# A gated cross-attention block with FFN: passes written out, GpSimd's bias additions moved, the first layer norm chain moved ahead of the last output tiles

## What was changed

The loops over the two passes are unrolled on every engine. `bo` is added by GpSimd after group 0 has accumulated into a tile, so VectorE waits for the addition from group 1 on. `b3` is no longer added to `acc`, but to the 128x512 residual tiles that the second FFN product loads; the sync engine's queue stores the tiles of `acc`. The first layer norm's variances, roots and first four normalised tiles come ahead of the last key/value evacuation (pass 0) or of the last two output tiles (pass 1), and the opening's evacuations run on without them.

```diff
 # SyncE
-            with sp.Fori(0, PASSES) as q:
+            for q in range(PASSES):
...
+                if q > 0:
+                    sp.wait_ge(resid_ready, q * F2N)
+                    alone(sp)
+                sp.dma_start(bias_row[:, :], bo).then_inc(brow_in, 16)
...
-                sp.wait_ge(bias_added, q * (2 * TILES) + TILES)
+                sp.wait_ge(w_ready, w_at(q, GROUPS - 1, W_G))
                 alone(sp)
                 sp.dma_start(bias_row[:, :], b3).then_inc(brow_in, 16)
...
+                load_w12(0)
+                for t in range(TILES):
+                    sp.wait_ge(o_free, q * (2 * ST_PASS) + (GROUPS - 1) * (2 * TILES) + (2 * t + 2 + CREDIT))
+                    alone(sp)
+                    sp.dma_start(x1_tiles[q, t], acc[:, t, :]).then_inc(x1_stored, 16)
+                load_w3a(0)
+                with sp.Fori(1, FC) as f:
+                    load_w12(f)
+                    load_w3a(f)
 # GpSimd
-                for t in range(TILES):
-                    pool.wait_ge(norm_ready[t % 2], q * TILES + (which * TILES // 2 + t // 2 + 1))
-                    nc.gpsimd.tensor_tensor(acc[:, t, :], acc[:, t, :], bias_row[:, :], ALU.add)\
-                        .then_inc(bias_added, 1)
-                    if which == 1:
-                        pool.wait_ge(bias_added, q * (2 * TILES) + (TILES + t + 1))
-                        alone(pool)
-                        pool.dma_start(x1_tiles[q, t], acc[:, t, :]).then_inc(x1_stored, 16)
+            def add_b3(q, n):
+                s, half = n % RES, n // TILES
+                pool.wait_ge(resid_in[s], q * (16 * in_slot[s]) + (16 * (n // RES) + 16))
+                alone(pool)
+                nc.gpsimd.tensor_tensor(resid[:, s, :], resid[:, s, :], bias_row[:, half * HALF:(half + 1) * HALF],
+                                        ALU.add).then_inc(resid_ready, 1)
...
-                add_bias(q, 0)
+                scale_row(q, 0)
+                for t in range(TILES):
+                    pool.wait_ge(o_free, q * (2 * ST_PASS) + (2 * t + 2 + CREDIT))
+                    nc.gpsimd.tensor_tensor(acc[:, t, :], acc[:, t, :], bias_row[:, :], ALU.add)\
+                        .then_inc(bias_added, 1)
                 for u in range(2):
                     split_w12_lo(q, 0, u)
-                add_bias(q, 1)
+                scale_row(q, 1)
...
-                for n in range(TILES + LOADS):
+                for n in range(F2N):
+                    add_b3(q, n)
 # ScalarE
-                        root(q, 0)
-                        first_items_hi(q, 0, 3)
-                        normalise_tokens(q, 0, 0)
-                        first_items_hi(q, 3, 5)
-                        normalise_tokens(q, 0, 2)
-                        first_items_hi(q, 8, 9)
+                        first_items_hi(q, 0, 17)
...
-                    act.wait_ge(w_ready, 5 * t // 4 + 2)
+                    act.wait_ge(w_ready, t + 2)
...
+                for t in range(TILES - 3, TILES):
+                    moments(q, t)
                 act.wait_ge(half_over, q * LOADS + LOADS)
                 alone(act)
-                act.wait_ge(w_ready, KVJ - 4)
+                act.wait_ge(w_ready, KVJ - 5)
...
-                for t in range(TILES - 3, TILES):
-                    moments(q, t)
+                root(q, 0)
+                normalise_tokens(q, 0, 0)
+                normalise_tokens(q, 0, 2)
                 groups(act, step, stream)
 # VectorE
+            def first_norm(q):
+                variances(q, 0)
+                inverse_roots(q, 0)
+                normalise_odd_tokens(q, 1)
+                normalise_odd_tokens(q, 3)
+
+            for s in range(KV_RING):
+                dve.wait_ge(w_ready, KVJ - KV_RING + (s + 1))
+                dve.wait_ge(kv_stored[s], 16 * (KVJ // KV_RING - 1))
+                evacuate_kv(KVJ - KV_RING + s, s)
+                if s == KV_RING - 2:
+                    first_norm(0)
...
-                        variances(q, 0)
-                        first_items_lo(q, 0, 1)
-                        inverse_roots(q, 0)
-                        first_items_lo(q, 1, 2)
-                        normalise_odd_tokens(q, 1)
-                        first_items_lo(q, 3, 5)
-                        normalise_odd_tokens(q, 3)
-                        first_items_lo(q, 8, 9)
+                        first_items_lo(q, 0, 17)
                         normalise_odd_tokens(q, 5)
...
-                            if first:
-                                dve.wait_ge(bias_added, q * (2 * TILES) + (t + 1))
+                            if not first:
+                                dve.wait_ge(bias_added, q * TILES + (t + 1))
...
+                    if n == F2N - 2 and q < PASSES - 1:
+                        first_norm(q + 1)
                     dve.wait_ge(t_ready, q * T_PASS + (ST_PASS + n + 1))
-                    dve.wait_ge(resid_in[s], q * (16 * in_slot[s]) + (16 * (n // RES) + 16))
+                    dve.wait_ge(resid_ready, q * F2N + n + 1)
```

More of the change, by code:

```diff
@@ L310, in build @@
         hid_ready = sem("hid_ready")
+        resid_ready = sem("resid_ready")
         hid_hi = sem("hid_hi")
@@ L381, in _, with load_w12 @@
                     spread_bias(q, g, w_at(q, g, 1 + W_CREDIT))
-                sp.wait_ge(bias_added, q * (2 * TILES) + TILES)
+                sp.wait_ge(w_ready, w_at(q, GROUPS - 1, W_G))
                 alone(sp)
                 sp.dma_start(bias_row[:, :], b3).then_inc(brow_in, 16)
-                sp.wait_ge(w_ready, w_at(q, GROUPS - 1, W_G))
-                alone(sp)
-                with sp.Fori(0, FC) as f:
+                def load_w12(f):
                     for u in range(2):
@@ L392, in _, with load_w3a @@
                         sp.dma_start(w12_raw[:, u, :], w12[f + u * FC]).then_inc(w12_in[u], 16)
+                def load_w3a(f):
                     sp.wait_ge(w3_ready, q * FC + f + 1)
@@ L468, in _, with scale_row @@
             pool.wait_ge(tanh_ready, 1)
-            def add_bias(q, which):
+            def scale_row(q, which):
                 pool.wait_ge(brow_in, q * 32 + (16 * which + 16))
@@ L495, in split_w3a_lo @@
                                         ALU.subtract).then_inc(w3_ready, 1)
-            with pool.Fori(0, PASSES) as q:
-                add_bias(q, 0)
+            for q in range(PASSES):
+                scale_row(q, 0)
[3 more added lines that the diff above has]
+                        .then_inc(bias_added, 1)
                 for u in range(2):
                     split_w12_lo(q, 0, u)
-                add_bias(q, 1)
+                scale_row(q, 1)
                 with pool.Fori(0, FC) as f:
                     split_w3a_lo(q, f)
-                for n in range(TILES + LOADS):
+                for n in range(F2N):
+                    add_b3(q, n)
                     if n < FC:
@@ L510, in _ @@
                             .then_inc(w3b_ready[n % 2], 1)
-                    if n >= TILES:
+                    if TILES <= n < TILES + LOADS:
                         pool.wait_ge(t_free, q * T_PASS + (ST_PASS + n + 1 + CREDIT))
@@ L666, in hidden @@
                             transpose_tokens(q, woven[(u, c)])
-            with pe.Fori(0, PASSES) as q:
+            for q in range(PASSES):
                 def step(g):
@@ L851, in hidden_chunk @@
                                      ACT.Copy).then_inc(w3_hi_ready, 1)
-            with act.Fori(0, PASSES) as q:
+            for q in range(PASSES):
                 def step(g):
@@ L911, in _ @@
                         moments(q, t - 3)
+                for t in range(TILES - 3, TILES):
+                    moments(q, t)
                 act.wait_ge(half_over, q * LOADS + LOADS)
                 alone(act)
-                act.wait_ge(w_ready, KVJ - 4)
+                act.wait_ge(w_ready, KVJ - 5)
                 act.dma_start(wq_sb[:, :, :], wq_v[0]).then_inc(wq_in, 16)
-                act.dma_start(bias_row[:, :], bo).then_inc(brow_in, 16)
                 act.dma_start(bqg[:, :], bq[0]).then_inc(kvg_in, 16)
@@ L987, in _ @@
                               .rearrange("p c n -> p (c n)"), s)
[L988 to L991, removed]
             def token_stats(t):
@@ L1110, in softmax @@
                         .then_inc(probs_ready, 1)
+            def first_norm(q):
[9 more added lines that the diff above has]
+                    first_norm(0)
             dve.wait_ge(tanh_ready, 1)
-            with dve.Fori(0, PASSES) as q:
+            for q in range(PASSES):
                 def step(g):
```

## What the kernel has to compute

```python
def reference(x, ctx, g_xattn, g_ffn, Wq, bq, Wkv, bkv, Wo, bo, w12, b12, w3, b3):
    # x (4, 512, 1024), ctx (4, 64, 1024), 32 heads on 8 key/value groups, HDIM 128
    q = (layernorm(x) @ Wq + bq).reshape(B, L, NKV, G, HDIM)
    k, v = split(ctx @ Wkv + bkv)                       # (B, 64, NKV, HDIM) each
    attn = softmax(einsum('blkgd,bmkd->bkglm', q, k) / sqrt(HDIM))
    o = einsum('bkglm,bmkd->blkgd', attn, v).reshape(B, L, NHEAD * HDIM)
    x = x + tanh(g_xattn[0]) * (o @ Wo + bo)
    x1, x2 = split(layernorm(x) @ w12.T + b12)          # 1024 each
    return x + tanh(g_ffn[0]) * ((silu(x1) * x2) @ w3.T + b3)
```

## Where the time went without the edit

| what | value |
|---|---|
| measured, median of 3 (range) | 1637.67 us (1635.78 to 1638.81) |
| span of the profiled execution | 1634.4 us |
| PE busy | 1595.9 us (98%) |
| DVE (VectorE) busy | 894.2 us (55%) |
| ACT (ScalarE) busy | 482.4 us (30%) |
| POOL (GpSimd) busy | 189.1 us (12%) |
| granted clock of PE, 848 to 856 us | 0.79 |
| PE busy in 848 to 856 us | 5.81 of 8.00 us |
| granted clock of PE, 856 to 870 us | 1.00 |

### Its profile

How to read it: one execution, slowest core, us unless ns; L and a number is a source line. 1 busy time by engine, 2 the same in 40 slices (tenths; PEclk the granted TensorE clock), 3 DMA queues, 4 the chain that set the end, 5 groups by cost and what they waited for, 6 DMA issues and landing times.

```text
span 1634.4 us, 26202 instructions
## 1 busy us (share of the span) xinstructions
PE 1595.9 (98%) x9376; PEld 1346.1 (82%) x9376; DVE 894.2 (55%) x1758; ACT 482.4 (30%) x830; POOL 189.1 (12%) x116
## 2 busy tenths in 40 slices
PE   7999999999999899999999999999999998999998
PEld 7878888888888788888877898798798787888886
DVE  7877666666666952221137666666666686222211
ACT  3623223223223443231164313313313335222200
POOL 5700000000000430002022000000000025000110
PEclk9999999999999999999999999999999999999999
DMA  9433023023021031112554203203113003111142
GB/s 323 154 144 113 7 106 112 6 106 112 6 106 46 31 137 48 48 64 87 178 179 159 81 33 112 73 39 112 67 46 112 29 17 136 64 64 64 46 141 78
DMA packets 53995, 146.67 MB, mean 90 GB/s; under 512 B 7408, under 2 KB 11696, under 8 KB 53936
## 3 DMA queue, kind: packets, MB, share of 16 engines
q1 hardware_dynamic: 46096, 121.53, 21.1%
q10 hardware_dynamic: 4768, 13.90, 2.4%
q0 software_dynamic: 3072, 10.49, 1.6%
HBM read 126.99 MB, written 18.91 MB: 89 GB/s over the span
## 4 chain that ended last, share of the span: by engine, by line
PE 93%; DVE 3%; issue 2%; ACT 1%; DMA 0%; DVEq 0%; ACTq 0%; SPq 0%
PE ps_s L526 11%; PE ps_s L528 11%; PE ps_s L527 11%; PE ps_o L526 10%; PE ps_o L528 10%; PE ps_o L527 10%; PE ps_t L528 4%; PE ps_t L527 4%; PE ps_t L526 4%; PE ps_w L579 3%; PE ps_s L571 3%; PE ps_w L571 3%; PE ps_t L579 3%; PE ps_t L632 2%; DVE xt_lo L1047 1%
## 5 line engine op out<-in xcount | busy, mean ns | idle before, releaser
L526 PE MATMUL ps_s<-work_hi,xt_hi 128*128 128x256 f32 x1024 | 292.6, 286 | 1.2 <-DVE work_lo L1053 1.2
L528 PE MATMUL ps_s<-work_hi,xt_lo 128*128 128x256 f32 x1024 | 289.7, 283 | 0.0
L527 PE MATMUL ps_s<-work_lo,xt_hi 128*128 128x256 f32 x1024 | 289.6, 283 | 0.0
L1169 DVE SCALAR_TENSOR_TENSOR acc<-ps_o,tanh_g,acc 128x512 f32<-128x512 f32 x256 | 190.8, 747 | 45.5 <-PE ps_o L528 36.6
L526 PE MATMUL ps_o<-work_hi,pt_hi 128*128 128x512 f32 x512 | 211.5, 413 | 0.0
L526 PEld LDWEIGHTS ps_s<-work_hi,xt_hi 128*128 128x128 f32 x1024 | 195.9, 191 | 15.6 <-issue 13.1
L528 PE MATMUL ps_o<-work_hi,pt_lo 128*128 128x512 f32 x512 | 201.1, 393 | 0.0
L527 PE MATMUL ps_o<-work_lo,pt_hi 128*128 128x512 f32 x512 | 200.5, 392 | 0.0
L527 PEld LDWEIGHTS ps_s<-work_lo,xt_hi 128*128 128x128 f32 x1024 | 196.1, 192 | 2.5
L528 PEld LDWEIGHTS ps_s<-work_hi,xt_lo 128*128 128x128 f32 x1024 | 196.1, 191 | 0.0
L1090 DVE TENSOR_TENSOR probs<-ps_s,sbias 128x256 f32<-128x256 f32 x128 | 54.3, 424 | 201.9 <-PE ps_s L528 201.8
(11 more groups left out here) (119 smaller groups left out, 3027.3 us busy)
## 6 DMA issues: line engine op xcount, KB each, us to landing
wo_sb<-wo SPq DMA_DIRECT2D x32, 1024.0 KB, 5.2
wq_sb<-wq_t SPq DMA_DIRECT2D x14, 2048.0 KB, 7.5
w_raw<-w SPq DMA_DIRECT2D x32, 512.0 KB, 4.0
wkv_sb<-wkv SPq DMA_DIRECT2D x16, 512.0 KB, 6.4
acc<-x ACTq DMA_DIRECT2D x16, 512.0 KB, 5.3
x_scratch<-acc POOLq DMA_DIRECT2D x16, 512.0 KB, 2.9
w_raw<-w SPq DMA_DIRECT2D x32, 256.0 KB, 2.9
resid<-x_scratch SPq DMA_DIRECT2D x32, 256.0 KB, 2.9
```

The costliest lines, as they stand in the source:

```text
L526: pe.matmul(ps, w_hi_ap, m_hi_ap, start=first, stop=False)
L527: pe.matmul(ps, w_hi_ap, m_lo_ap, start=False, stop=False)
L528: return pe.matmul(ps, w_lo_ap, m_hi_ap, start=False, stop=last)
L1169: nc.vector.scalar_tensor_tensor(out=acc[:, t, cols], in0=ps_o[half][:, :], scalar=tanh_g[:, 0:1], in1=acc[:, t, cols], op0=ALU.mult, op1= ...
```

## A guess before measuring

The prediction took TensorE to bound the kernel, with waiting in four short places to be won. Its terms, 7 + 4 + 5 - 2 = 14 us, took 1637.7 to 1624 us, range 1615 to 1632.

## On the chip

The edit saved 1.5% of the run time.

The kernel after takes 1613.56 us (median of 4 runs, 1613.23 to 1614.42) against 1638.24 us for the kernel before on the same chip: a ratio of 0.9853, 95% interval 0.984 to 0.9866. That is 24.7 us by the medians. The forecast was 1624 us with a range of 1615 to 1632, so the direction was right and the gain about 1.8 times the one forecast (24.7 against 13.7 us).

A forecast was written before the change was run, and what follows sets the result against it.

The forecast's parts named there:

- The bound: Whole kernel: TensorE busy 1595.9 of 1634.4 us; almost all winnable time is waiting in two pass openings and two second layer norms.
- The opening of pass 1: First key product to first score: about 12 us plus latency instead of 17.67, another 2 us behind it; 7 us gained.
- the loop's turn: Opening of pass 1: 2.29 us of issue, which the change takes out.
- the excess of one held normalisation: Opening of pass 1: one normalisation took 2.58 us while GpSimd added biases, against 0.81 us for another.
- The opening of pass 0: Start of pass 0: no loop turn, last key/value evacuation delayed by a microsecond or two; 4 us gained.
- The second layer norms: TensorE waits 3.3 us per pass for transposed tokens' low part; additions and stores leave; 2.5 us per pass, 5 in all.
- The price of the moved additions: Group 0's softmax: eight additions stretch VectorE operations by 1.8 us each, 14 us twice, mostly hidden; 2 us charged.
- The other side: Group 0: stretched softmax operations hold TensorE, 29 us, some 20 showing against 16 gained; near 1642 us; slower given 0.04.

## Looking back

### Why the direction was right and the size wrong

The main cause: GpSimd's additions of the two bias rows to 128x1024 tiles met VectorE's `tensor_scalar` and `tensor_tensor` operations whose tiles all lie in SBUF, and these lasted until the addition was over. Reductions, reciprocals and operations with an input in PSUM were not held. With the additions of `b3` and their stores put back the kernel took 1625.07 us instead of 1613.56, 11.5 us more, and with the stores alone only 0.5 us more (1614.02). With the additions of `bo` put back behind the moved chain it took 1622.30, 8.7 us more. With the chain alone put back it took 1614.78, 1.2 us more, and writing out the passes alone, without the rest, brings 4.3 us.

Of the 22.3 us between the two traces the second layer norms are 10.6. The two openings give 10.8: additions 3.5 and 2.9 us (the opening stretches of the kernel with the passes written out only, 72.17 and 71.57 us, against those of the kernel after with the chain put back, 68.62 and 68.70), the loop over the passes 2.7 in pass 1, the chain 0.9 in each. So the additions are about 17 of the 22.3 us.

The Trainium skill, page "SBUF — State Buffer", section "Who interferes with whom", says that VectorE and GpSimd share one pair of SBUF ports as an exclusive lock, taken by VectorE's `tensor_scalar` in its fast modes and for reading by a `tensor_tensor` with both inputs in SBUF, and never by `tensor_reduce`. The traces agree: `tensor_scalar` and `tensor_tensor` on SBUF went from 0.81 to 2.58 and from 0.42 to 2.60 us, while the reductions kept 0.41 us and the subtractions with an input in PSUM 0.68 us. No row tells in which mode a `tensor_scalar` ran.

**The bound.** The forecast said that the time to be won is waiting in the two openings and the two second layer norms. This was right about the places: all but 1.6 us of the 22.3 us between the traces came from there. But 5.4 of the 22.3 us is shorter busy time of the same matmuls, and not waiting.

**The opening of pass 1, forecast 7 us.** The length from first key product to first score was forecast as about 12 us and came out as 12.22 us; the stretch up to group 1 gained 6.5 us, of which the start of the pass gave 0.7 us back. The size was near, but its parts were not sized, so luck had a share in it: the forecast took out the loop's turn, the chain's own steps and normalisations, and the excess of one held normalisation, and did not divide the 7 us among them. Without the loop over the passes the stretch falls by 2.7 us, without the additions by 2.9; the chain brings 0.9 us, and pass 1 starts 0.7 us later behind the second FFN product, where the first key product waits 0.45 us for the load of the keys. The chain's own operations, 2.5 us of VectorE, were counted as if VectorE had no slack in the opening, and with the additions gone it has: putting the chain back lengthened the opening by 0.9 us.

**The opening of pass 0, forecast 4 us.** Measured 4.3 us, of which the additions are 3.5 and the chain 0.9.

**The second layer norms, forecast 2.5 us each: the term that failed.** They gained 5.5 and 5.1 us. I priced them by one wait of TensorE's list, 3.3 us for the low part of the transposed tokens, and took less than that. The same place in the kernel before has two more costs. The held operations of VectorE there:

```profile
560.22 2.20 DVE L1109 TENSOR_TENSOR probs<-probs,row_sum 128x256 f32<-128x256 f32 x1
...
566.93 2.80 DVE L1013 TENSOR_SCALAR var_eps<-mean_var 128x2 f32<-128x2 f32 x1
...
581.64 1.69 DVE L1024 TENSOR_TENSOR shift<-rstd 128x2 f32<-128x2 f32 x1
```

TensorE's waits in this stretch (503.73 to 576.10 us):

```profile
PE ps_s L550 <- DVE xt_lo L1047: 3.3, 1, 3.3
PE ps_t L632 <- DVE probs L1109: 1.6, 1, 1.6
```

The stretches around and behind the longer wait (the granted clock last but two):

```profile
568.00:570.00 2.00, 0.00 (x0) 0.00 (x0) 2.00 (x3) 1.60 (x3) 1.70 (x1) 1.00 0.61 240
...
572.00:574.00 2.00, 2.00 (x8) 1.61 (x7) 2.00 (x4) 0.65 (x2) 1.41 (x1) 0.50 0.42 172
...
568.00:576.00 8.00, 5.28 (x20) 4.37 (x21) 7.86 (x16) 2.94 (x6) 5.22 (x4) 0.79 0.41 164
```

The three operations need 0.43, 0.17 and 0.16 us alone. Two of them lie in the stretch and cost VectorE 4.4 us; the third, at 581.64, lies behind it, where the total did not change. In the kernel after only 0.5 us of the wait for the low part is left and the wait for the probabilities is gone, so 2.8 + 1.6 = 4.4 us of TensorE's waits went. The rest is clock: behind the wait of 3.3 us part of the stretch ran at the lower of TensorE's two levels, 1.2 instead of 2.4 GHz (granted clock 0.50 from 572 to 574 us, 0.79 over the 8 us, in the kernel after 1.00 throughout). This shows as busy time, not as a wait: 67.45 us in that stretch before, 66.23 after, 1.2 us. Together 4.4 + 1.2 = 5.6 us, against the 5.5 us gained. What the forecast left out is the second wait, for the held scaling of the probabilities, and the slower clock.

**The price of the moved additions, forecast 2 us: about 1 us.** Additions behind the accumulation of a tile were taken to stretch a VectorE operation each. In the kernel after most of them start when VectorE has just accumulated, and end before its next operation that is open to them. Of eight per pass one holds such an operation:

```profile
114.26 2.39 POOL L485 TENSOR_TENSOR acc<-acc,bias_row 128x1024 f32<-128x1024 f32 x1 [3.47 <-DVE acc L1157]
120.09 2.39 POOL L485 TENSOR_TENSOR acc<-acc,bias_row 128x1024 f32<-128x1024 f32 x1 [3.44 <-DVE acc L1157]
```

```profile
117.41 0.43 DVE L1087 TENSOR_TENSOR probs<-probs,row_max 128x256 f32<-128x256 f32 x1
...
120.58 2.18 DVE L1091 TENSOR_TENSOR probs<-probs,row_sum 128x256 f32<-128x256 f32 x1
```

The addition at 114.26 is over at 116.65, 0.8 us ahead of the subtraction at 117.41. The one at 120.09 is not over in time and holds the scaling at 120.58. TensorE waits 0.5 us for those probabilities, in each pass.

**Not in the forecast: the tail, 1.5 us.** From the end of VectorE's last operation to the end of the span the kernel before needs 5.7 us, the kernel after 4.2. It was 5.4 to 5.7 us in each kernel in which GpSimd's queue stores the tiles of `acc`, and 4.1 to 4.2 us in each where it doesn't. Which part of the end costs the time wasn't tried.

**The other side, 1642 us.** It supposed that the stretched operations of group 0 would hold TensorE. That was refuted: one operation per pass was stretched, and the stretch of group 0 with the opening got shorter (74.24 to 67.76 us in pass 1).

In sum: 4 + 7 were near (4.3 and 5.8 with the later start), the layer norms 10.6 instead of 5, the charge of 2 us was about 1 us and is contained in the openings' gain, the tail brought 1.6. This makes the 22.3 us of the traces. The timed medians differ by 24.7 us; 2.2 of the further 2.4 us is that the profiled execution of the kernel before was a fast one (about 1636.0 us against the median of 1638.24).

### What to carry to other kernels

When GpSimd works beside VectorE, list the VectorE operations whose duration is far above that of their group, and look at each for a wait of the engine that sets the end; add all such waits, and the fall of its clock behind them, which hides in its busy time. The excess of the held operations is no price by itself: 8.3 us of it in an opening cost 4.6 us, 4.4 us in the second layer norm cost 5.5 us, and in the computation of the keys and values seven held operations with 16.8 us of excess (14 to 52 us of the kernel before) cost nothing that shows: TensorE has no wait there. Place GpSimd's work behind an event after which VectorE has nothing open to it for a while, as behind the accumulation here: the same eight additions cost 8.7 us over two passes in the opening and about 1 us of TensorE's waits there. Take such collisions away before shortening VectorE's list: with them the opening was no shorter for the chain moved ahead (72.36 and 72.42 against 72.17 and 71.57 us), without them it was 0.9 us shorter.

### What the runs showed of the hardware

A VectorE step on 128x2 values took 2.80 us instead of 0.17 beside a GpSimd addition on 128x1024 of 2.35 us, so a tiny operation is held as long as a large one. (It was recorded from 566.93, the addition from 567.35 to 569.70; GpSimd's queue issued a store just before, and which of the two held the first 0.4 us is not shown.) The length of a held operation depends on when it starts within the addition: the same 128x256 `tensor_tensor` took 2.60 us when it began 0.24 us into one and 1.50 us when it began 1.6 us into one. It goes both ways: in the kernels before and after, GpSimd's 128x512 subtraction that writes `w3a_lo` took 1.75 to 1.79 us where a VectorE subtraction of two SBUF tiles had begun less than 0.1 us ahead, and 1.28 to 1.30 us where that one was practically over; VectorE's kept its 0.68 to 0.69 us. Stores issued from GpSimd's queue in the passes went with an end of the kernel that is 1.2 to 1.6 us longer, though the last of them was over long before; no run shows why.
